# A down projection in which each tile's transposes and products form two parts at column 1024

**Profile.** The page is one execution under the profiler, slowest core; times in us unless marked ns, Lnnn a source line. Parts: engine busy times, 40 slices in busy tenths (PEclk is TensorE's granted clock), DMA queues, the critical chain, the costliest instruction groups (busy, mean ns, idle before and its releaser), DMA issues.

```text
span 794.8 us, 13284 instructions
## 1 busy us (share of the span) xinstructions
PE 623.6 (78%) x4488; PEld 359.6 (45%) x4488; DVE 611.6 (77%) x1129; ACT 362.3 (46%) x459; POOL 321.0 (40%) x332
## 2 busy tenths in 40 slices
PE   0540377898888987743999999999999167999997
PEld 0530263555545554532555555555545033555553
DVE  0798887688888987896687888788784768998950
ACT  0483277899999998832112211211211123333411
POOL 6567502556565664421311121111110355676721
PEclk9895589999999999875999999999999677999999
DMA  5864731222222221172300000000000000122111
GB/s 150 330 240 169 247 123 32 62 70 87 57 82 74 67 76 49 46 229 84 107 1 0 0 0 0 0 0 0 1 27 1 0 0 14 55 79 67 62 59 67
DMA packets 35832, 55.99 MB, mean 70 GB/s; under 512 B 6240, under 2 KB 20576, under 8 KB 35280
## 3 DMA queue, kind: packets, MB, share of 16 engines
q1 hardware_dynamic: 31648, 37.19, 14.4%
q0 software_dynamic: 4144, 18.29, 6.6%
HBM read 30.94 MB, written 18.22 MB: 62 GB/s over the span
## 4 chain that ended last, share of the span: by engine, by line
PE 42%; DVE 31%; issue 12%; ACT 6%; POOL 4%; DMA 4%; SPq 1%; DVEq 1%; POOLq 0%; ACTq 0%
PE PS L959 20%; PE PS L1011 13%; DVE H L1411 4%; PE PS L999 3%; DVE mixed L1385 3%; DMA w_gu<-in_w_gu_t,idx_in 2%; ACT H L1134 2%; PE PS L777 2%; DVE H L1404 1%; POOL w_down L494 1%; DVE w_gu L1339 1%; DVE H L1312 1%; DVE XG L1308 1%; POOL H L532 1%; DVE h_blk L1629 1%
## 5 line engine op out<-in xcount | busy, mean ns | idle before, releaser
L959 PE MATMUL PS<-w_gu,mixed 128*128 128x464 f16 (+1 forms) x1152 | 229.3, 358 | 5.5 <-DVE mixed L1611 4.6
L959 PEld LDWEIGHTS PS<-w_gu,mixed 128*128 128x128 f16 x1152 | 112.1, 98 | 114.6 <-issue 7.9
L1011 PE MATMUL PS<-w_down,qa_all 128*128 128x512 f16 (+1 forms) x352 | 109.0, 392 | 6.8 <-DVE mixed L1758 6.8
L540 POOL TENSOR_TENSOR H<-H 128x1024 f16<-128x1024 f32 x32 | 77.5, 2421 | 59.4 <-ACT H L1140 58.7
L1385 DVE TENSOR_REDUCE mixed<-PS 128x2 f32<-128x1024 f32 x64 | 77.9, 1218 | 10.9 <-PE PS L777 5.3
L599 POOL TENSOR_TENSOR qa_all<-qa_all,a_blk 128x512 f32<-128x512 f32 x16 | 16.9, 1056 | 155.4 <-DVE qa_all L1532 155.4
L1215 ACT ACTIVATE mixed<-PS,sc 128x464 f32<-128x464 f32 (+1 forms) x48 | 30.6, 638 | 104.5 <-PE PS L959 104.5
L1134 ACT ACTIVATE H<-PS 128x1024 f32<-128x1024 f32 x64 | 65.7, 1027 | 11.2 <-PE PS L802 10.4
L1011 PE MATMUL PS<-w_down,mixed 128*128 128x512 f16 (+1 forms) x176 | 68.6, 390 | 0.0
L821 PEld LDWEIGHTS PS<-mixed,H 128*128 128x128 f16 x1536 | 54.8, 99 | 29.8 <-issue 25.4
L1140 ACT CAST H<-H 128x1024 f16<-128x1024 f32 x64 | 67.0, 1048 | 1.5
(11 more groups left out here) (184 smaller groups left out, 1172.9 us busy)
## 6 DMA issues: line engine op xcount, KB each, us to landing
H<-h_blk SPq DMA_DIRECT2D x192, 32.0 KB, 1.8
wt_scratch<-H SPq DMA_DIRECT2D x10, 512.0 KB, 2.7
H<-in_x SPq DMA_DIRECT2D x16, 256.0 KB, 5.3
qa_all<-in_ctx_in SPq DMA_DIRECT2D x16, 256.0 KB, 2.7
x_scratch<-H SPq DMA_DIRECT2D x16, 256.0 KB, 2.0
xt_scratch<-H SPq DMA_DIRECT2D x16, 256.0 KB, 2.9
xg<-x_scratch SPq DMA_DIRECT2D x16, 256.0 KB, 2.7
out_y<-xg SPq DMA_DIRECT2D x16, 256.0 KB, 2.1
```

The costliest lines, as they stand in the source:

```text
L540: nc.gpsimd.tensor_tensor(p_lo[slot], p32[half], p_hi[slot], ALU.subtract).then_inc(p_lower_ready[half], 1)
L959: last = nc.tensor.matmul(PS[:, 2 * w + slot, 0:w_n], a[u][:, jt * P:(jt + 1) * P], b[:, cc:cc + w_n], start=(k == 0), stop=(k == 3 * NT - 1))
L1011: last = nc.tensor.matmul(PS[:, 6 + u, :], a[u][0:r, it * P:(it + 1) * P], b[0:r, it * N:(it + 1) * N], start=(k == 0), stop=(k == 3 * IT ...
```

**Old kernel.**

| | us |
|---|---|
| time, median of 3 (lowest, highest) | 795.6 (794.92, 797.54) |
| time of the profiled execution; its span | 796.65; 794.8 |
| last chunk of the last hidden tile written by VectorE | 619.91 to 620.59 |
| block maxima of the last tile (L1629) | 1.58 |
| maximum over partitions done, scale arithmetic begins | 623.88 |
| first tile divided (L1688) | 624.75 to 626.34 |
| first rounding (L1706) begins | 628.39 |
| first transposes (L999); first product (L1011) | 635.95; 641.94 |
| last product read by ScalarE (L1267) | 789.73 |
| steady tile: L1706, L1707, L1713 on VectorE | 1.59, 1.46, 0.30 |
| one pair's outliers on VectorE (L1730 to L1746) | 707.20 to 712.57 |
| L1254 (magnitude), L1261 (1280 columns of the upper half) on ScalarE | 1.32, 1.23 |
| L648, L655 on GpSimd (1376 and 1248 columns) | 2.54, 2.32 |

**Reference program.**

```python
def _quant_act(x2d, reorder_index, select_num):
    g = jnp.maximum(jnp.max(jnp.abs(x2d)) / GSCALE_DIV, 1e-08)   # over the whole tensor
    xr = (x2d / g)[:, reorder_index]
    n = xr.shape[1] - select_num
    normal = _fp8_block_qdq(xr[:, :n])
    outl = xr[:, n:]
    q1 = _fp8_block_qdq(outl)
    q2 = _fp8_block_qdq(outl - q1)
    return jnp.concatenate([normal, q1, q2], axis=1), g
...
h = jax.nn.silu(gate) * up
Am, gm = _quant_act(h, ri_mid, SELECT)
Wd = _quant_w(w_down, ri_mid, SELECT)
y = Am @ Wd.T * gm
```

**Patch.** Each tile is handled in two parts: columns 0 to 1023 (8 pieces) and the other 352 (3 pieces). The first part's transposes wait only for `times_scale_h`, the second part's also for the outliers; the products of each part wait for the halves of that part alone. TensorE interleaves the parts of a pair's two tiles, and the second parts' products of a pair come behind the first transposes of the next pair. The first pair's outliers are quantised together, as in all other pairs. At the entry of the stage the maximum over partitions is taken by a transpose on TensorE and a reduction on VectorE in place of GpSimd's all-reduce, 928 columns of the last tile's block maxima are reduced before its last chunk arrives, and two steps on the reciprocals (the last tile's, and the limit for tiles 2 to 15) come behind the first rounding.

```diff
@@ over the stage's helpers @@
-        FIRST = PS[:, 7, :]
+        H_TOPS = PS[:, 6, 0:P]
+        SPLIT = 8
+        K_TILES = [range(0, SPLIT), range(SPLIT, IT)]
 
         def kept(t):
-            return o_q[:, t % 2 * SELECT:(t % 2 + 1) * SELECT] if t >= 2 else FIRST[:, 0:SELECT]
+            return o_q[:, t % 2 * SELECT:(t % 2 + 1) * SELECT]
@@ gpsimd @@
-            pool.wait_ge(h_max_rows, 1)
-            nc.gpsimd.partition_all_reduce(H_MAX, sc[:, 26:27], P, RMAX).then_inc(h_max_all, 1)
...
-            def down_pass(ii, ahead):
-                for u in range(2):
-                    i2, u2, a2 = later(ii, u, 2)
-                    i4, u4, a4 = later(ii, u, 4)
-                    if a2 <= ahead:
-                        times_scale_h(i2, u2)
-                    if a4 <= ahead:
-                        over_scale(i4, u4)
-                    if u == 1:
-                        final(ii, 0)
-                    elif ii > 0:
-                        final(ii - 1, 1)
-
-            pool.wait_ge(h_scales, 2)
+            def down_pass(ii):
+                more = ii + 1 < PAIRS
+                times_scale_h(ii, 0)
+                if more:
+                    over_scale(ii + 1, 0)
+                times_scale_h(ii, 1)
+                if ii > 0:
+                    final(ii - 1, 0)
+                    final(ii - 1, 1)
+                if more:
+                    over_scale(ii + 1, 1)
+
+            pool.wait_ge(h_scales, 1)
+            pool.wait_ge(h_divided[0], 1)
             over_scale(0, 1)
             pool.wait_ge(h_scales, 3)
-            times_scale_h(0, 0)
-            pool.wait_ge(h_divided[0], 1)
-            over_scale(1, 0)
-            times_scale_h(0, 1)
-            over_scale(1, 1)
             for ii in range(PAIRS):
-                down_pass(ii, min(2, PAIRS - 1 - ii))
-            final(PAIRS - 1, 1)
+                down_pass(ii)
+            for u in range(2):
+                final(PAIRS - 1, u)
@@ tensor @@
+            pe.wait_ge(h_max_rows, 1)
+            nc.tensor.transpose(H_TOPS, sc[:, 26:27].broadcast_to([P, P]), ident[:, :]).then_inc(h_max_all, 1)
+
+            def h_transpose(ii, u, part):
                 since(pe, h_rescaled[u], ii + 1)
-                since(pe, h_outliers, ii + 2 if ii else u + 1)
-                if u == 1:
-                    since(pe, h_upper[0], ii + 1)
-                    since(pe, h_lower_ready[0], ii + 1)
-                else:
-                    since(pe, h_upper[1], ii)
-                    since(pe, h_lower_ready[1], ii)
-                for it in range(IT):
+                if part == 1:
+                    since(pe, h_outliers, ii + 1)
+                pii, pu = (ii, 0) if u else (ii - 1, 1)
+                since(pe, h_upper[pu], 2 * pii + 1 + part)
+                since(pe, h_lower_ready[pu], 2 * pii + 1 + part)
+                for it in K_TILES[part]:
                     r = rows(it)
                     last = nc.tensor.transpose(PS[0:r, it // 4, (it % 4) * P:(it % 4 + 1) * P],
                                                rounded(ii, u)[:, it * P:it * P + r], ident[:, :])
                 last.then_inc(h_transposed[u], 1)
 
-            def down(ii, u):
-                since(pe, h_upper[u], ii + 1)
-                since(pe, h_lower_ready[u], ii + 1)
-                since(pe, y_scaled_ready, ii * 2 + u - 1)
-                k = 0
-                for it in range(IT):
+            def down(ii, u, its):
+                part = its[0] // SPLIT
+                since(pe, h_upper[u], 2 * ii + 1 + part)
+                since(pe, h_lower_ready[u], 2 * ii + 1 + part)
+                if its[0] == 0:
+                    since(pe, y_scaled_ready, ii * 2 + u - 1)
+                for it in its:
                     r = rows(it)
-                    for a, b in ((ht_hi, wd_hi), (ht_hi, wd_lo), (ht_lo, wd_hi)):
+                    for k, (a, b) in enumerate(((ht_hi, wd_hi), (ht_hi, wd_lo), (ht_lo, wd_hi))):
                         last = nc.tensor.matmul(PS[:, 6 + u, :], a[u][0:r, it * P:(it + 1) * P],
-                                                b[0:r, it * N:(it + 1) * N], start=(k == 0), stop=(k == 3 * IT - 1))
-                        k += 1
-                last.then_inc(y_done[u], 1)
-
-            def down_pass(ii, ahead):
-                for u in range(2):
-                    i1, u1, a1 = later(ii, u, 1)
-                    first = ii == 0
-                    if a1 <= ahead and not first:
-                        h_transpose(i1, u1)
-                    down(ii, u)
-                    if first:
-                        h_transpose(i1, u1)
-
-            h_transpose(0, 0)
+                                                b[0:r, it * N:(it + 1) * N], start=(it == 0 and k == 0),
+                                                stop=(it == IT - 1 and k == 2))
+                if its[-1] + 1 in (SPLIT, IT):
+                    last.then_inc(y_done[u], 1)
+
+            HALF_A = SPLIT // 2
             for ii in range(PAIRS):
-                down_pass(ii, min(2, PAIRS - 1 - ii))
+                h_transpose(ii, 0, 0)
+                if ii > 0:
+                    h_transpose(ii - 1, 1, 1)
+                    down(ii - 1, 0, K_TILES[1])
+                    down(ii - 1, 1, K_TILES[1])
+                down(ii, 0, range(0, HALF_A))
+                h_transpose(ii, 1, 0)
+                down(ii, 0, range(HALF_A, SPLIT))
+                down(ii, 1, range(0, HALF_A))
+                h_transpose(ii, 0, 1)
+                down(ii, 1, range(HALF_A, SPLIT))
+            h_transpose(PAIRS - 1, 1, 1)
+            for u in range(2):
+                down(PAIRS - 1, u, K_TILES[1])
@@ scalar @@
-                elif ii == 1:
-                    since(act, h_kept, 2)
-                elif ii > 1:
-                    since(act, h_outliers, ii + 1)
+                else:
+                    since(act, h_outliers, ii)
...
-            def h_hi(ii, u):
-                since(act, h_transposed[u], ii + 1)
-                since(act, y_done[u], ii)
-                FULL, r = HID // P * P, rows(IT - 1)
-                nc.scalar.copy(ht_hi[u][:, 0:FULL], HT[:, 0:FULL])
-                nc.scalar.copy(ht_hi[u][0:r, FULL:FULL + P], HT[0:r, FULL:FULL + P]).then_inc(h_upper[u], 1)
+            def h_hi(ii, u, part):
+                since(act, h_transposed[u], 2 * ii + 1 + part)
+                since(act, y_done[u], 2 * ii - 1 + part)
+                A, FULL, r = SPLIT * P, HID // P * P, rows(IT - 1)
+                if part == 0:
+                    nc.scalar.copy(ht_hi[u][:, 0:A], HT[:, 0:A]).then_inc(h_upper[u], 1)
+                else:
+                    nc.scalar.copy(ht_hi[u][:, A:FULL], HT[:, A:FULL])
+                    nc.scalar.copy(ht_hi[u][0:r, FULL:FULL + P], HT[0:r, FULL:FULL + P]).then_inc(h_upper[u], 1)
 
             def y_scaled(ii, u):
-                since(act, y_done[u], ii + 1)
+                since(act, y_done[u], 2 * ii + 2)
                 since(act, out_ready[u], ii)
                 nc.scalar.activation(y_out[u], PS[:, 6 + u, :], ACT.Identity, scale=H_OUT).then_inc(y_scaled_ready, 1)
 
-            def down_pass(ii, ahead):
-                for u in range(2):
-                    i1, u1, a1 = later(ii, u, 1)
-                    i3, u3, a3 = later(ii, u, 3)
-                    if a3 <= ahead:
-                        h_magnitude(i3, u3)
-                    if a1 <= ahead:
-                        h_hi(i1, u1)
-                    if u == 1:
-                        y_scaled(ii, 0)
-                    elif ii > 0:
-                        y_scaled(ii - 1, 1)
+            def down_pass(ii):
+                h_magnitude(ii, 1)
+                h_hi(ii, 0, 0)
+                if ii > 0:
+                    h_hi(ii - 1, 1, 1)
+                    for u in range(2):
+                        y_scaled(ii - 1, u)
+                h_hi(ii, 1, 0)
+                if ii + 1 < PAIRS:
+                    h_magnitude(ii + 1, 0)
+                h_hi(ii, 0, 1)
 
             h_magnitude(0, 0)
-            h_magnitude(0, 1)
-            h_hi(0, 0)
-            h_magnitude(1, 0)
             for ii in range(PAIRS):
-                down_pass(ii, min(2, PAIRS - 1 - ii))
-            y_scaled(PAIRS - 1, 1)
+                down_pass(ii)
+            h_hi(PAIRS - 1, 1, 1)
+            for u in range(2):
+                y_scaled(PAIRS - 1, u)
@@ vector @@
+                    if ahead == 0 and u == 1:
+                        last_max(0, CSTART[2])
                     hidden(ii, 3 * u + 2)
+
+            ch_last = Chain(dve, h_max_steps, (TILES - 1) * 3, 4)
+            def last_max(lo, hi):
+                for slot in range(2):
+                    dve.wait_ge(h_ready[slot], PAIRS * 3 - (slot if hi < HID else 0))
+                t = TILES - 1
+                ch_last.step(nc.vector.tensor_reduce(h_blk[:, t * HB + lo // BLK:t * HB + hi // BLK],
```

(117 more changed lines are left out.)

**Outcome.** The edit saved 1.6% of the run time.

The changed kernel takes 783.0 us (median of 4, 780.6 to 786.3) beside 795.3 us of the kernel before (median of 4 in the same runs). The ratio is 0.984, 95% interval 0.981 to 0.988, so it is faster by 12.3 us. The profiled execution spans 779.4 us; before it was 794.8. So the stages are counted from that moment.

What follows compares the result with a forecast made beforehand. The prediction took TensorE to bound the down stage once it runs, at 16.65 us a pair. From 795.6 us it took 19 us gained and added 2 us for VectorE's loop: about 779 us, range 774 to 788.

Steps and rivals of the forecast that it cites:

- two waits of TensorE that vanish: In the down stage's first pairs, TensorE's waits of 3.4 and 5.1 us for VectorE's work go, 8.5 us gained.
- less time at the low clock: Behind the two waits in pairs 0 and 1, slow-clock time falls from about 7 us to 2.
- an earlier first product: At the down stage's entry, the first product comes at 636.5 us instead of 641.94, 5.4 us earlier.
- a longer steady pair: Each of seven pairs grows from 16.65 us by 0.2 to 0.3 us, 2 us lost in all.
- VectorE's own loop: In each steady pair, VectorE's chained roundings, magnitudes, outliers and lower halves take 16.9 us, without slack beside TensorE's 16.65.
- The arithmetic ahead of the first division: At the entry, fewer columns of maxima and reciprocals moved back bring the first division about 1.1 us forward.
- 0.6 behind it: At the entry, the limit for the other tiles, moved behind the first rounding, gives 0.6 us more.
- The strongest way to slower: Handovers between ScalarE, VectorE and GpSimd miss their turn, TensorE stalls 3.4 us in seven pairs, about 803 us; slower 0.04.

**Why the prediction was right, and where its sum was not.**

The prediction said 779 us, faster, with a range of 774 to 788; measured were 783.0 beside 795.3. Its sum had four terms: two waits of TensorE that vanish (8.5 us), less time at the low clock (5 us), an earlier first product (5.4 us) and, against them, a longer steady pair (2 us).

**Two waits of TensorE vanish, 8.5 us: right, and part of the main cause.** Before, TensorE stood 3.4 us ahead of the second tile's products and 5.1 us ahead of the fourth tile's transposes, both times for VectorE's lower half of a whole tile. After, neither wait is in the trace.

**Slow-clock time falls by about 5 us: right.** Between the first and the last product the kernel before had 147.8 us for work that takes 131.9 at its steady rates (16 tiles of 7.12 and 15 transposes of 1.20); without the 8.5 us of waits 7.4 are left, and they are slow products and transposes, such as the first 33 products in 9.43 us instead of 7.12. After the change only the first twelve products were slow, 4.11 us instead of 2.59, so the term is 5.9 (in a second trace with the same entry those twelve took 5.28 us and the eight transposes behind them 1.08 instead of 0.87, which would make it 4.5). The granted clock was 0.84 and 0.78 in the first 34 us behind the first product before, and 1.00 from 4.1 us on after. By the Trainium skill, page "TensorE: Matmul & The Clock Gate", section "Part 1: The HAM clock gate", the array runs at 1.2 GHz until it has been busy for a while and falls back when it idles. The trace agrees: behind each of the two waits products start 0.43 us apart at first, and 0.216 from then on.

**The main cause** of the 12.3 us is these two together: TensorE, which bounds the stage, has no wait above 0.2 us left behind its first product, as the new order of the first two pairs feeds it in time. In this order the first eight pieces of a tile no longer wait for its outliers, the work of both tiles is interleaved, and the outliers of the first pair are quantised together. From the first product to the last it took 136.2 us instead of 147.8. Two runs bear on it. The kernel before, with only its first pair's order on TensorE and ScalarE changed, lost the first wait and kept the second at 5.2 us, and took 791.3 us, where the kernel before took 794.6 in the same runs. The changed kernel with its first parts waiting for the outliers again (and the second parts moved to let it run) took 858.1 us, 27.2 us a pair. So a better order of TensorE and ScalarE in the first pair gives only part of the gain, and this interleaved order gives none unless its first part runs ahead of the outliers. How the rest divides is not shown: parts without the interleaving were not tried, nor the joint outliers alone, which take VectorE 5.4 us in the first pair where the two single runs took 4.0 each.

**The steady pair gets longer, 2 us in all: right in size, wrong in its reason.** The pair went from 16.65 to 16.98 us, seven times 0.33, which is 2.3. The prediction held VectorE's own loop responsible, with the outliers' 5.4 us in it and no slack. VectorE is busy 15.06 us of the 16.98, and with 1.28 us of its outlier steps left out the pair stayed at 16.98. The loop that sets it, by the chain of waits, leaves the outliers out: the last three transposes of a tile (0.34), ScalarE's upper half and magnitude (0.22 and 1.34), a rounding (1.60 and 1.47), a lower half (0.41 and 0.21), then 21 products, 8 transposes and 24 products (4.70, 0.87, 5.18), with some 0.6 of handovers between them.

**The entry brings the first product 5.4 us forward: wrong, it was 1.2.** This is the term that failed. It is 4.2 us short, and forecast and result are 4.0 apart; the other three terms add up to 12.1 us where the forecast had 11.5. (All four measured terms make 13.3 us, the stage gained 12.7; the 0.6 between them is not accounted for.) The arithmetic ahead of the first division came 1.1 us sooner, as forecast. Behind it two things were priced at nothing:

- The step on all block scales was taken at its old 0.93 us. It ran beside GpSimd's first division, which the change starts right behind VectorE's, and took 2.93 us. With that division held back until the step was done the step took 0.93 us again and the first rounding began 2.0 us sooner. By the Trainium skill, page "SBUF — State Buffer", section "Who interferes with whom", a `tensor_scalar` of VectorE in a two-port mode and a GpSimd instruction share one pair of ports, and whichever starts first keeps it to its end. The trace agrees: the step ended 0.73 us behind the division's end, nearly the 0.93 that it takes alone. A rounding with one input in PSUM took its usual 1.59 us beside the division, once that was held back.
- GpSimd's multiplication by the scales was forecast to start with the end of the first rounding. It waits on a counter for the third step of the scales, and the change had moved that third step behind the rounding, although the multiplication doesn't read it. It started 2.1 us late. With the wait put on the second step it started at once; the first transposes came 2.0 us sooner and the first product only 0.9, as the same port conflict then stretched a step of 86 columns from 0.21 to 1.56 us.

With both mended the first product came after 18.5 us instead of 21.5 (22.7 before), against 17.3 by the forecast. The 1.2 us that are left are about what the step of 86 columns loses here too, 1.50 us instead of 0.21, ahead of the second tile's rounding and the first lower half. In this trace the stage was only 1.6 of the 3.0 us shorter: the first twelve products took 5.28 us instead of 4.11 and the eight transposes behind them 1.09 instead of 0.87. That is no cost of the earlier start, as one execution with the changed kernel's own entry had the same slow start (5.28 and 1.08) and a stage of 164.2 us, 2.9 above this one. The totals, 778.8 beside 783.0 us, are too scattered to show the difference.

The entry's edits alone, on the kernel before, gave no gain: 795.9 us, ratio 1.002 (1.000 to 1.004), with the first product 1.9 us later. The forecast had counted them as a gain of 1.7 us (1.1 ahead of the division, 0.6 behind it).

The strongest way to slower, a wait of 3.4 us in each pair, did not come; the waits are 0.2 us. With the first parts waiting for the outliers TensorE did stand about 6.6 us in each pair, and the time was 858.1 us.

**What to carry to other kernels.**

Where one engine bounds a stage, look at its waits in the first passes of the pipeline and at the granted clock behind them: here two waits of 8.5 us in all cost some 6 more in slow products, and an order in which a tile's first part doesn't wait for the slowest step removed both. When a step moves, look for each wait that counts its semaphore, and ask what now runs beside it on the other engine: both errors of the entry's term are of these two kinds. And a loop between engines is added up with the hand-overs and with the steps of all engines in it; an engine's busy sum (15.06 of 16.98 us) did not tell what set the period.

**What the runs showed of the hardware.**

- A `tensor_scalar` on VectorE, SBUF to SBUF in float32, waits for a GpSimd `tensor_tensor` that is under way: 1376 columns 2.93 us instead of 0.93, 86 columns 1.50 and 1.56 instead of 0.21; one of a single column kept its 0.21. A reciprocal of 86 columns beside it took its 0.68 us, and a rounding with one input in PSUM its 1.59. The recorded time of the step includes the time that it was held.
- In the two kernels with the all-reduce on GpSimd that were looked at here, its next operation began 3.0 and 2.8 us after VectorE's step that it waited for had ended (630.15 for 627.19, 629.45 for 626.65); in four kernels without it the next began within 0.15 us. The cause was not tried. In the kernel before this late start kept the division out of the scales step's way.
- The clock rose at different times after the first product: 2.8 us in the changed kernel and 5.6 in the one with fewer steps on the outliers, both behind the same entry with 2.5 us of idle ahead of that product. Where GpSimd's multiplication by the scales no longer waited for a step that it doesn't read, it rose after 3.3 us, and with the first division held back as well after 5.6, both with 3.5 us of idle. What decides it was not tried. A difference of a microsecond between two single traces can be this alone.
